# A fused attention and feed-forward block on 8 cores: attention scores as 32-row products over four PSUM banks, most of the weight preparation placed behind the first norm of the result, two weight parts added by GpSimd

### What is the reference?

```python
def _layernorm(x, axis=-1, eps=1e-05):
    m = jnp.mean(x, axis=axis, keepdims=True)
    v = jnp.var(x, axis=axis, keepdims=True)
    return (x - m) / jnp.sqrt(v + eps)
...
        # attention a, per block of 64 positions
            qb, kb, vb = xs
            scores = jnp.einsum('bhid,bhjd->bhij', qb, kb) * intra_decay[None]
            o_intra = jnp.einsum('bhij,bhjd->bhid', scores, vb)
            o_inter = jnp.einsum('bhid,bhde->bhie', qb * q_decay[None, :, :, None], S)
            S_new = blk_decay[None, :, None, None] * S + jnp.einsum('bhjd,bhje->bhde', kb * k_decay[None, :, :, None], vb)
            return (S_new, o_intra + o_inter)
...
        # feed-forward
        w_up = dequant4bit(w_up_q, w_up_scale).T
        y1 = x1 @ w_up + b_up + x1 @ w_up_lora_a @ w_up_lora_b
        x2 = jax.nn.relu(y1)
        w_down = dequant4bit(w_down_q, w_down_scale).T
        y2 = x2 @ w_down + b_down + x2 @ w_down_lora_a @ w_down_lora_b
...
x = x + attn_a(_layernorm(x)); x = x + ffn(_layernorm(x)); x = x + attn_b(_layernorm(x)); x = x + ffn(_layernorm(x))
```

### Which lines change?

The queries are no longer copied once for each head. Four copies (`q_alone`) hold even or odd heads alone, and a product of 32 rows, which are two heads, gives the scores of both; four such products, on different rows of TensorE, go to four different banks (`quad`). VectorE reads the same amount of scores as before, from two or four banks at a time. The values' bias is added by TensorE, and their copy out of PSUM goes from VectorE to ScalarE. Part 2 is made after eight of the twelve multiplications by the decays, part 3 behind the norm, and parts 4 to 7 in the up stage; the waits of TensorE for the parts are split accordingly. For parts 4 and 5 ScalarE copies the LoRA product into SBUF and GpSimd adds it. The LoRA operand has an SBUF buffer of its own, and VectorE casts a third of it.

```diff
-        bank = [ctx.enter_context(nc.psum_tensor(f"bank{i}", [P, 512], F32)) for i in range(8)]
-        T, M, S, O = bank[0:2], bank[2:4], bank[4:6], bank[6:8]
+        bank = [ctx.enter_context(nc.psum_tensor(f"bank{i}", [P, 512], F32)) for i in range(4)]
+        quad = ctx.enter_context(nc.psum_tensor("quad", [P, 4 * 512], F32))
+        in_quad = [quad[:, 512 * r:512 * (r + 1)] for r in range(4)]
+        T, M, S, O = bank[0:2], in_quad[0:2], in_quad[2:4], bank[2:4]
         U = S + M
...
-        lora_r = h_lows[:, 0:L_ALL]
+        lora_r = sb("lora_r", [P, L_ALL], F32R)
+        products = sb("products", [P, 2, 512])
...
+        FILLS = [(sl, g, sl * 256, 256) for g in range(KT) for sl in (0, 1)] + [(sl, g, (2 * g + sl - 2) * P, P) for g in range(KT) for sl in (2, 3)]
+
+        def fill_of(i):
+            return i // 2 if i < 8 else i - 4
 
...
             sl, g, h0, nh, nq = GROUPS[i]
...
             h = g * HG + h0
-            return dve.tensor_tensor(probs[:, i % 4, :].rearrange("p (h q) -> p h q", h=nh), S[i % 2][:, :].rearrange("p (h q) -> p h q", h=nh),
...
+            banks = quad[:, :].rearrange("p (r c) -> p r c", r=4)[:, h0 // 2:(h0 + nh) // 2, c0:c0 + width]
+            return dve.tensor_tensor(probs[:, i % 4, :].rearrange("p (r e q) -> p r e q", e=2, q=nq), banks.rearrange("p r (e q) -> p r e q", e=2),
+                                     decay[:, h:h + nh, 0:nq].rearrange("p (r e) q -> p r e q", e=2), ALU.mult)
...
-        PART_BANKS = [S, S] + [T] * 6
+        PART_BANKS = [S, O] + [T] * 6
+
+        ADDED_BY_POOL = (4, 5)
+
+        def wait_whole(e, i):
+            if i in ADDED_BY_POOL:
+                e.wait_ge(s["added"], ADDED_BY_POOL.index(i) + 1)
+            else:
+                e.wait_ge(s["dequantised"], sum(j not in ADDED_BY_POOL for j in range(i + 1)))
...
 
+            causal(1)
+
             pool.wait_ge(s["qT_ready"], 2)
-            for h0, h1 in ((0, 4), (4, POOL_HEADS)):
-                pool.tensor_tensor(q_heads[:, 1, h0:h1, :], qT[:, 1, :].unsqueeze(1).broadcast_to([P, h1 - h0, NQ]),
-                                   head_mask[:, h0:h1].unsqueeze(2).broadcast_to([P, h1 - h0, NQ]), ALU.mult).then_inc(s["mask_pool"], 1)
-            causal(1)
...
+            def product_added(i):
+                pool.wait_ge(s["ab_moved"], i - 3)
+                pool.wait_ge(s["scaled"], i + 1)
+                pool.tensor_tensor(PARTS[i], PARTS[i], products[:, i - 4, :], ALU.add).then_inc(s["added"], 1)
+
+            product_added(4)
+            product_added(5)
             down_low(0)
-            pool.wait_ge(s["xn1"], 2)
             down_low(1)
             down_low(2)
             down_low(3)
...
-            act.activation(lora_r, lora_f, ACT.Copy).then_inc(s["lora_hi"], 1)
+            act.activation(lora_r[:, 0:HID], lora_f[:, 0:HID], ACT.Copy).then_inc(s["lora_hi"], 1)
...
             act.wait_ge(s["qT_ready"], 2)
-            for hh in range(HG):
-                act.activation(q_heads[:, 0, hh, :], qT[:, 0, :], ACT.Copy, scale=head_mask[:, hh:hh + 1]).then_inc(s["mask_act"], 1)
+            act.wait_ge(s["v_zero"], 1)
+
+            def each_alone(g):
+                for parity in range(2):
+                    act.activation(q_alone[:, g, parity, :], qT[:, g, :], ACT.Copy, scale=cst[:, C_PARITY + parity:C_PARITY + parity + 1]).then_inc(s["q_alone"], 1)
+
+            def values_moved(pair):
+                act.wait_ge(s["v_proj"], pair + 1)
+                for sl in (2 * pair, 2 * pair + 1):
+                    act.activation(v_blocks(sl, 0, H), T[pair][:, (sl % 2) * D:(sl % 2) * D + D].rearrange("p (a b d) -> p a b d", b=2, d=HD),
+                                   ACT.Copy).then_inc(s["v_ready"], 1)
+
+            each_alone(0)
+            each_alone(1)
+            values_moved(0)
+            values_moved(1)
             decays(HG, H).then_inc(s["exps"], 1)
             act.wait_ge(s["masks_in"], 16)
             for g in range(KT):
                 ins = act.activation(q_decay[:, g, :], cst[:, C_POS:C_POS + P], ACT.Exp, scale=nslope_col[:, g:g + 1])
             ins.then_inc(s["exps_small"], 1)
-            for hh in range(POOL_HEADS, HG):
-                act.activation(q_heads[:, 1, hh, :], qT[:, 1, :], ACT.Copy, scale=head_mask[:, hh:hh + 1]).then_inc(s["mask_act"], 1)
 
             def weights_high(i):
-                act.wait_ge(s["dequantised"], i + 1)
+                wait_whole(act, i)
                 act.activation(PARTS_HI[i], PARTS[i], ACT.Copy).then_inc(s["up_hi" if i < 4 else "dn_hi"], 1)
...
-            weights_high(3)
...
             def attended(i):
                 ps, g, cols_ = PV_DONE[i]
-                act.wait_ge(s["o_ready"], i + 1)
...
             attended(0)
             attended(1)
-            weights_high(4)
             deviations(2, 0, 2)
-            weights_high(5)
             attended(2)
+            attended(3)
...
+            def hidden(k, i):
...
                 act.activation(xT_hi[:, kt, 0:OWN], features(O[0])[:, kt, :], ACT.Copy).then_inc(s["hi1"], 1)
+            def product_moved(i):
+                _, product = PART_BANKS[i]
+                act.wait_ge(s["ab_ps"], i + 1)
+                act.activation(products[:, i - 4, :], product[:, :], ACT.Copy).then_inc(s["ab_moved"], 1)
+
+            weights_high(3)
+            product_moved(4)
+            hidden("0", 0)
+            product_moved(5)
+            weights_high(4)
+            hidden("0", 1)
+            weights_high(5)
 
             act.wait_ge(s["v_proj"], 2)
             act.wait_ge(s["wb_in"], 16)
             for kt in range(KT):
                 act.activation(wb_hi[:, kt, :], wb_f[:, kt, :], ACT.Copy).then_inc(s["wb_hi"], 1)
+            deviations(3, 2, 3)
+            hidden("0", 2)
             weights_high(6)
-            attended(3)
...
-            hidden("0", 0)
+            hidden("0", 3)
             weights_high(7)
-            for i in range(1, HIDDEN_GROUPS["0"]):
-                hidden("0", i)
-            deviations(3, 2, 3)
...
-            for first, (c0, c1) in enumerate(((0, HID), (HID, L_ALL))):
+            dve.wait_ge(s["lora_in"], 16)
+            dve.tensor_scalar(lora_r[:, HID:L_ALL], lora_f[:, HID:L_ALL], 1.0, 0.0, ALU.mult, ALU.add).then_inc(s["lora_cast"], 1)
+
+            def lora_low(first, c0, c1):
                 dve.scalar_tensor_tensor(out=lora_r[:, c0:c1], in0=low(lora_r[:, c0:c1]), scalar=cst[:, C_LOW + first:C_LOW + first + 1], in1=lora_f[:, c0:c1],
...
+            dve.wait_ge(s["lora_cast"], 1)
+            lora_low(1, HID, L_ALL)
+            dve.wait_ge(s["lora_hi"], 1)
+            lora_low(0, 0, HID)
...
-            dve.wait_ge(s["row_in"], 16)
-            dve.wait_ge(s["v_zero"], 1)
-            for sl in range(SLOTS):
-                dve.wait_ge(s["v_proj"], sl // 2 + 1)
-                dve.tensor_tensor(v_blocks(sl, 0, H), T[sl // 2][:, (sl % 2) * D:(sl % 2) * D + D].rearrange("p (a b d) -> p a b d", b=2, d=HD),
-                                  row[:, W_BV:W_BV + D].rearrange("p (a b d) -> p a b d", b=2, d=HD), ALU.add).then_inc(s["v_ready"], 1)
             part(1)
...
-                dve.wait_ge(s["scores_ready"], i + 1)
+                dve.wait_ge(s["scores_ready"], 2 * (i // 4 + 1) if i < 8 else len(FILLS))
...
             dve.wait_ge(s["lora_lo"], 2)
-            part(2)
+            for i in range(4):
+                decayed(i)
             states_begin()
-            decayed(0)
-            decayed(1)
             states_sums()
-            decayed(2)
-            decayed(3)
             states_first()
             decayed(4)
-            part_scaled(3)
+            decayed(5)
             states_second()
-            decayed(5)
-            part_whole(3)
             decayed(6)
             decayed(7)
+            part(2)
+            decayed(8)
             attended_low(0)
-            dve.wait_ge(s["dn_in"], 16)
-            part_scaled(4)
-            part_whole(4)
-            part_scaled(5)
+            decayed(9)
             attended_low(1)
-            part_whole(5)
...
-            decayed(8)
+            decayed(10)
+            decayed(11)
             dve.wait_ge(s["xb0"], 2)
             residual(0)
-            decayed(9)
             residual(1)
             for t in range(2):
                 statistics("x1_ready", x1[t], t, t + 1)
             inverse_std(2, range(2))
             normalise("1", x1, range(2))
-            decayed(10)
-            decayed(11)
-            part_scaled(6)
-            part_whole(6)
+            dve.wait_ge(s["dn_in"], 16)
+            part(3)
             split_lo("1", KT, slice(0, OWN), features(O[0]))
+            part_scaled(4)
             attended_low(2)
-            part_scaled(7)
-            part_whole(7)
             attended_low(3)
+            part_scaled(5)
             residual(2)
             statistics("x1_ready", x1[2], 2, 3)
-            hidden_low("0")
+            hidden_rest(dve, "0", 0)
```

(147 more changed lines are left out.)

16 lines of the change are left out of this document (3 added, 13 removed).

### What does the profiler show before the change?

One profiled execution on the slowest core, in us unless ns is written; L12 is line 12 of the kernel. 1 busy time (PEld: TensorE's weight loads), 2 busy tenths in 40 slices (PEclk: granted clock), 3 DMA queues, 4 the chain that ended last, 5 costly groups with the idle time before them and its releaser, 6 DMA issues.

```text
span 104.9 us, 2151 instructions; the slowest of 8 cores (103.7 to 104.9 us)
## 1 busy us (share of the span) xinstructions
PE 95.8 (91%) x844; PEld 80.1 (76%) x844; DVE 68.6 (65%) x173; ACT 49.2 (47%) x112; POOL 42.7 (41%) x40
## 2 busy tenths in 40 slices
PE   0996699968999999989999999999999999999990
PEld 0444489946444656669999999989999999899980
DVE  0495356996999969799455666393999368452301
ACT  4125899999930430463524042256499421244000
POOL 7002584995942999344599042000293000000000
PEclk9999999999999999999999999999999999999999
DMA  2979999996000020000000002000000000000011
GB/s 42 227 179 274 310 280 256 283 364 235 3 0 0 3 100 6 0 0 0 6 0 0 0 4 47 6 0 0 3 0 6 0 6 0 0 0 0 6 50 50
DMA packets 3034, 7.21 MB, mean 69 GB/s; under 512 B 464, under 2 KB 1360, under 8 KB 2768
## 3 DMA queue, kind: packets, MB, share of 16 engines
q1 hardware_dynamic: 3024, 7.07, 23.7%
HBM read 6.67 MB, written 0.26 MB: 66 GB/s over the span
## 4 chain that ended last, share of the span: by engine, by line
PE 73%; DVE 10%; DMA 7%; issue 2%; SPq 2%; ACT 2%; DVEq 0%
PE bank L1016 9%; PE bank L1017 9%; PE bank L1015 9%; PE bank L1188 8%; DMA qkv_f<-wqkv 7%; PE bank L1031 4%; PE bank L1371 4%; PE bank L1203 3%; PE bank L1057 3%; PE bank L1338 3%; PE bank L1052 2%; PE bank L1053 2%; PE bank L1259 2%; PE bank L1143 2%; PE bank L1212 2%
## 5 line engine op out<-in xcount | busy, mean ns | idle before, releaser
L1188 PE MATMUL bank<-q_heads,kT 128*128 128x512 f32 x24 | 12.1, 606 | 0.0
L1015 PE MATMUL bank<-dn_hi,h_hi 128*128 128x256 f32 x40 | 11.6, 289 | 0.0
L1016 PE MATMUL bank<-dn_hi,h_lows 128*128 128x256 f32 x40 | 11.3, 283 | 0.0
L1017 PE MATMUL bank<-dn_lo,h_hi 128*128 128x256 f32 x40 | 11.3, 281 | 0.0
L346 DVE SCALAR_TENSOR_TENSOR h_lows<-bank,h_hi 128x512 fp32r<-128x512 f32 x10 | 6.8, 688 | 6.6 <-ACT h_hi L596 6.6
L596 ACT ACTIVATE h_hi<-bank 128x512 fp32r<-128x512 f32 x10 | 6.0, 599 | 9.2 <-PE bank L1017 7.4
L1015 PE MATMUL bank<-xT_hi,up_hi 128*128 128x256 f32 (+1 forms) x36 | 10.1, 280 | 0.0
L1016 PE MATMUL bank<-xT_hi,up_lo 128*128 128x256 f32 (+1 forms) x36 | 10.0, 279 | 0.0
L1017 PE MATMUL bank<-xT_lo,up_hi 128*128 128x256 f32 (+1 forms) x36 | 10.0, 279 | 0.0
L396 POOL TENSOR_TENSOR qkv_lo<-qkv_f,qkv_hi 128x256 fp32r<-128x256 f32 x6 | 5.1, 876 | 10.3 <-ACT qkv_hi L506 6.8
L482 POOL TENSOR_TENSOR decay<-after,cst 128x512 f32<-128x512 f32 x4 | 4.2, 1090 | 10.1 <-ACT after L640 10.1
(11 more groups left out here) (188 smaller groups left out, 268.1 us busy)
## 6 DMA issues: line engine op xcount, KB each, us to landing
up_f<-up_q SPq DMA_DIRECT2D x1, 1024.0 KB, 12.9
dn_f<-dn_q SPq DMA_DIRECT2D x1, 1024.0 KB, 16.4
qkv_f<-wqkv SPq DMA_DIRECT2D x2, 384.0 KB, 7.0
attending<-lora SPq DMA_DIRECT2D x1, 768.0 KB, 9.7
row<-rows SPq DMA_DIRECT2D x1, 576.0 KB, 14.4
xin<-x SPq DMA_DIRECT2D x2, 256.0 KB, 3.5
qkv_f<-wb SPq DMA_DIRECT2D x1, 512.0 KB, 7.7
cst<-table SPq DMA_DIRECT2D x1, 320.0 KB, 7.8
```

The source lines that it names most:

```text
L1015: pe.matmul(ps, a_hi, b_hi, start=start, stop=False)
L1016: pe.matmul(ps, a_lo, b_hi, start=False, stop=False)
L1017: return pe.matmul(ps, a_hi, b_lo, start=False, stop=stop)
L1188: pe.matmul(S[i % 2][:, :], slot_keys(kT[:, g, :], sl), q_heads[:, g, h0:h0 + nh, QSLICE[sl]], start=True, stop=True).then_inc(s["scores_r ...
```

### How fast was the old version?

| | |
|---|---|
| time, median of 2 runs | 112.59 us (107.07 and 118.11) |
| profiled execution, own time | 107.07 us |
| its span, slowest core (core 1) | 104.9 us |
| spans of the 8 cores | 103.7 to 104.9 us |
| granted clock of the cores | 0.998 to 1.000 |
| PE busy | 95.8 us (91%) |
| PE weight loads | 80.1 us (76%) |
| DVE busy | 68.6 us (65%) |
| ACT busy | 49.2 us (47%) |
| POOL busy | 42.7 us (41%) |

### What happened to the run time?

Change in run time: +3.3%.

| | before | after |
|---|---|---|
| median of all runs | 108.52 us (12 runs) | 111.33 us (13 runs) |
| ratio after / before | | 1.033, 95% interval 1.027 to 1.039 |
| spans of the 8 cores, profiled execution | 103.7 to 104.9 us | 107.1 to 109.0 us |
| granted clock of the cores | 0.998 to 1.000 | 0.953 to 0.984 |

What follows compares the result with a forecast made beforehand. The prediction took TensorE to bound the kernel from 20 to 50 us, VectorE close behind and the bound after the change. It summed -3.7 and +3.3 to about -0.4 us: 106.6 us, range 104.6 to 108.6, against 107.07.

Steps and rivals of the forecast that it cites:

- The score products: In the attention, 24 score records taking 10.3 us of TensorE were to cost about 2.6 us, 7.7 us less.
- The up stage: Start of the feed-forward's up products: expected 3.7 us earlier than about 46.9 us.
- The front: From 20 to 50 us: bound by TensorE, busy about 9.7 of each 10 us, with VectorE at 9.
- The up and down stages: In the feed-forward: TensorE waits some 2.3 us and takes 1 us of moved matmuls, 3.3 us given back.
- GpSimd's chain of additions and low parts: In the up stage: part 3's low half, two additions and four low halves in series, 9 us.
- VectorE's parts 6 and 7, norm and hidden groups: Before the down stage: VectorE must finish parts 6 and 7, a norm and two hidden groups for its operands.
- The sum: At the first down product: -3.7 + 3.3, about -0.4 us, with what follows TensorE-bound and unchanged.

### Why was the prediction wrong?

The main cause, as far as the runs show it: feed-forward weight parts 3, 4 and 5 were moved out of the attention, and parts 6 and 7 further back, into the up and down products, where TensorE had been full and now waits for VectorE. From the first down product to the next up stage TensorE took 5.97 us before and 9.48 us after (median of 8 cores). That is 3.5 of the 3.9 us by which the kernel grew, summed over the six stretches that follow each other from the query projection to the end. About half of it is one ordering: VectorE and ScalarE do the third token tile's norm ahead of part 7 and of two hidden groups, and with that norm moved behind them the stretch took 7.58 us, on all eight cores (ratio to the kernel before 1.021 instead of 1.033, with intervals that overlap). With three parts made in front of the residual again, and the rest in its former place too, the stretch was 5.98 us.

That last kernel was no faster all the same (ratio 1.033): the way from the query projection to the up stage took 36.6 us in it, 31.2 in the changed kernel and 32.2 before. So the place of the loss is shown, and that it follows the parts; that the new scores would have been faster with the parts left in place is not shown. Whether its 36.6 us come from the parts standing in a row or from the new scores themselves stays open.

Point by point:

- The score products were forecast to fall from 10.3 to 2.6 us of TensorE, by the rate of other 32-row products. They took 1.15, 1.15 and, at full clock, 1.23 us, 3.5 us in all (4.4 as they ran, the last at half clock). The step was right in kind and 0.9 us short.
- The up stage was forecast to begin 3.7 us earlier, by VectorE being freed of about 4 us of parts and 1.4 us of copies. It began 1.0 us earlier. This step failed, and it is the larger part of the miss, 2.7 of 4.3 us. In the changed kernel TensorE waited 6.6 us between the query projection and the up stage (0.6, 0.3, 0.7, 3.4, 0.5, 0.5 and 0.6), against 1.9 in the kernel before, 3.4 of it for the running states (the sums over earlier blocks, which VectorE makes), and VectorE waited 3.4 us for scores: 1.6 for the first, which stand behind the value projection, and 1.8 for those that stand behind the wait for the states and ran at half clock (with matmuls that do nothing in that wait, the second of these was gone). Most of the time that TensorE saved came back as waits. Two of VectorE's operations took 2.37 us beside GpSimd instead of 0.97 alone; with GpSimd's work moved off them the stretch to the states was 0.84 us shorter.
- The front was read as bound by TensorE from 20 to 50 us, busy about 9.7 of each 10. That holds from 30 us on. From 20 to 30 us it was busy 8.75 of 10, less than VectorE's 9.04, and waited 1.3 us for a weight part of VectorE's; so VectorE's queue already set part of the pace. The stretch on the slowest core of the kernel before (busy time and count of TensorE, its weight loads, VectorE, ScalarE and GpSimd, then the granted clock):

```profile
20.00:30.00 10.00, 8.75 (x58) 5.80 (x57) 9.04 (x22) 9.82 (x24) 8.84 (x6) 1.00 0.51 191
```

- The up and down stages were forecast to stretch by 3.3 us: 2.3 of waits and 1 of moved matmuls. The up stage grew by 1.1 us, 0.4 of it a wait for part 6 and 0.7 the moved matmuls and their edges, forecast at 1. The down stretch grew by 3.5 us. On the cores where the clock stayed up it grew by 3.0 us, 2.5 of them waits that the profile names; on the four where it fell, by 4.0 to 4.5 us. Both stages together are 4.6 us, so this term was mis-sized by 1.3 us, and what it had too small were the waits and the clock behind them.
- GpSimd's chain of additions and low parts was named first as what makes TensorE wait, and VectorE's parts 6 and 7, norm and hidden groups second. With the two additions on VectorE the wait stayed at 2.0 us and the kernel was no faster. What TensorE waited for was VectorE's queue; 0.5 us of wait for one of GpSimd's low parts came on top.
- TensorE's work was priced at the clock of the profile before, where 1.00 was granted throughout the first 100 us. After the wait of 3.4 us it was 0.50 for six microseconds on the slowest core (between three and seven on the eight), at 1.2 GHz instead of 2.4. With matmuls that do nothing put into both waits, the median core was 0.8 us faster, so the clock is about a fifth of the loss. It was not the main cause: of what TensorE then won at full clock, 1.5 us was waited for VectorE's and ScalarE's attention output (2.0 us instead of 0.5).
- The sum was -0.4 us at the first down product, with all behind it unchanged. At that product the two kernels were within 0.3 us of each other (40.5 and 40.8 us from the query projection), and the 3.5 us were lost in the products that follow it. From the next up stage on it held: 43.80 and 44.04 us.

So the sum of -3.7 and +3.3 us should have been -1.0 and +4.6, with 0.2 behind them.

### What carries over to other kernels?

Where one engine is full and the next is 90% full, cheaper work on the first may buy little, and moving the second's work to a later stage has to be priced in that stage: here the first stage gave 1.0 us and the later one took 4.6. When work is deferred into a stage that streams, look at the queue order of the engine that feeds it, and put what the stream needs first (there the next product's operands) ahead of what is needed a stage later; that alone was 1.9 us of the stretch. A queue that waits a few microseconds for another can also slow what it does next, as TensorE's clock showed.

### What did the runs show of the hardware?

TensorE's granted clock fell in or after its own waits. Stretches of 1 us of the changed kernel, core 7 (busy time and count of each engine, then the granted clock):

```profile
29.00:30.00 1.00, 0.00 (x0) 0.00 (x0) 1.00 (x2) 0.00 (x0) 0.80 (x1) 1.00 0.00 0
30.00:31.00 1.00, 0.00 (x0) 0.00 (x0) 1.00 (x3) 0.00 (x0) 0.00 (x0) 1.00 0.00 0
31.00:32.00 1.00, 0.00 (x0) 0.00 (x0) 1.00 (x5) 0.00 (x0) 0.00 (x0) 0.95 0.00 0
32.00:33.00 1.00, 0.62 (x3) 0.62 (x4) 1.00 (x4) 0.00 (x0) 0.53 (x1) 0.50 0.00 0
...
37.00:38.00 1.00, 1.00 (x16) 0.62 (x7) 1.00 (x3) 0.08 (x1) 1.00 (x2) 0.50 0.00 0
38.00:39.00 1.00, 1.00 (x6) 0.85 (x5) 0.32 (x1) 0.16 (x1) 1.00 (x2) 0.64 0.43 88
39.00:40.00 1.00, 0.47 (x3) 0.20 (x2) 0.74 (x2) 0.22 (x1) 1.00 (x2) 1.00 0.46 174
```

TensorE stood still for three microseconds, the clock went to half, and it stayed there through six microseconds. The Trainium skill, page "TensorE: Matmul & The Clock Gate", section "What's actually happening", has the two states of 1.2 and 2.4 GHz, with the lower one after idle time; the trace agrees. The clock does not fall everywhere alike: in this profiled execution, behind the same wait of 2.0 us for the fifth down product, four cores fell to half clock and took 9.97 to 10.44 us from the first down product to the next up stage, four stayed at full clock and took 8.96 to 8.98 us.

VectorE's operations with two SBUF inputs were slowed by GpSimd's: the first two running states took 1.43 and 0.94 us beside its multiplication of the queries by their decays, and 0.49 and 0.48 us with that started behind them. An operation with one of its two inputs in PSUM was not: the addition of a LoRA product to a weight part took 0.69 us beside GpSimd (at 18.20 us of the changed kernel, core 7) and 0.69 alone (at 21.16 us). The Trainium skill, page "GPSIMD Engine Reference", section "Specifications", says that GpSimd shares its SBUF interfaces with VectorE and that the contention is with instructions with two SBUF inputs (and some others); these numbers agree.
